# Second weights and bias rows of an expert mixture issued by another engine

## The diff under test

`w2` and `b2` are no longer issued by SyncE but by ScalarE, on ScalarE's own queue, under a new semaphore `v_loaded`. ScalarE issues tile 0's pair before its first copy, the pairs of tiles 1 and 2 after it, and the pair of tile j+3 after gelu(j+1) and the copy of tile j+2, once VectorE has read the result of down(j). SyncE keeps the rows and `w1`. TensorE waits for `w1` alone before `up`, and for `w2` and `b2` before `down`.

```diff
@@ embed_attend_experts0
+        v_loaded = [sem(f"v_loaded{b}") for b in range(NW)]
@@ SyncE, load_weights(j)
                     sp.dma_start(w1[b], M.dram["w1_0"][bass.ds(e, 1)].rearrange("a p n -> (a p) n")).then_inc(w_loaded[b], 16)
-                    if j >= NW:
-                        sp.wait_ge(ye_based, j - NW + 1)
-                    sp.dma_start(w2[b], M.dram["w2_0"][bass.ds(e, 1)].rearrange("a p n -> (a p) n")).then_inc(w_loaded[b], 16)
-                    sp.dma_start(b2[b][:, :], M.dram["b2_0"][bass.ds(e, 1), :].rearrange("a n -> (a n)").partition_broadcast(128)
-                                 ).then_inc(w_loaded[b], 16)
@@ ScalarE
+                def load_down(j):
+                    e, b = act.value_load(table[0:1, 0, j:j + 1], min_val=0, max_val=E0 - 1), j % NW
+                    if j >= NW:
+                        act.wait_ge(ye_based, j - NW + 1)
+                    act.dma_start(w2[b], M.dram["w2_0"][bass.ds(e, 1)].rearrange("a p n -> (a p) n")).then_inc(v_loaded[b], 16)
+                    act.dma_start(b2[b][:, :], M.dram["b2_0"][bass.ds(e, 1), :].rearrange("a n -> (a n)").partition_broadcast(128)
+                                  ).then_inc(v_loaded[b], 16)
+
+                act.wait_ge(table_ready, 1)
+                load_down(0)
                 copy_xe(0)
+                load_down(1)
+                load_down(2)
                 gelu(0)
                 copy_xe(1)
                 for j in range(TILES0):
@@
                         gelu(j + 1)
                     if j + 2 < TILES0:
                         copy_xe(j + 2)
+                    if j + NW < TILES0:
+                        load_down(j + NW)
@@ TensorE, up(j)
-                    pe.wait_ge(w_loaded[j % NW], 48 * (j // NW + 1))
+                    pe.wait_ge(w_loaded[j % NW], 16 * (j // NW + 1))
@@ TensorE, down(j)
+                    pe.wait_ge(v_loaded[j % NW], 32 * (j // NW + 1))
```

## The computation

```
# x: tokens x 256, w1: 8 x 256 x 1024, b1: 8 x 1024, w2: 8 x 1024 x 256, b2: 8 x 256
chosen, weight = top_2_experts(x @ gate_w)
for each token and each of its 2 experts e:
    hid = gelu(x @ w1[e] + b1[e])
    h[token] += weight * (hid @ w2[e] + b2[e])
```

## Baseline

| | |
|---|---|
| time, median of 3 | 1599.92 us |
| profiled execution, its own time | 1597.43 us |
| its span | 1595.5 us |
| TensorE busy (PE) | 1242.8 us, 78% |
| VectorE (DVE) | 726.7 us, 46% |
| ScalarE (ACT) | 540.2 us, 34% |
| GpSimd (POOL) | 390.4 us, 24% |
| `w1`, `w2` products (L1142, L1153) | 102.9 and 93.9 us |
| queue q1 (SyncE's transfers) | 171.76 MB |
| queue q10 | 5.45 MB |

### Profiler output for the unedited kernel

How to read it: one execution, slowest core, us unless ns; L and a number is a source line. 1 busy time by engine, 2 the same in 40 slices (tenths; PEclk the granted TensorE clock), 3 DMA queues, 4 the chain that set the end, 5 groups by cost and what they waited for, 6 DMA issues and landing times. The chain is left out here.

```text
span 1595.5 us, 22082 instructions
## 1 busy us (share of the span) xinstructions
PE 1242.8 (78%) x7258; PEld 999.2 (63%) x7258; DVE 726.7 (46%) x2016; ACT 540.2 (34%) x1440; POOL 390.4 (24%) x275
## 2 busy tenths in 40 slices
PE   4999993899994888759576662948898887499993
PEld 3888872888883555534254452726777776498882
DVE  3776752000103778724565551533566565122223
ACT  4444441323331344434211041424443443133331
POOL 1000133111111111000000034041156547455452
PEclk8898975999997999959787755957999998799996
DMA  7720015899995400000200033492513113499998
GB/s 238 228 78 1 21 30 158 300 309 307 309 287 160 149 1 1 1 0 1 84 0 0 0 104 84 127 299 84 154 45 77 47 48 77 117 292 298 286 299 177
DMA packets 136803, 210.51 MB, mean 132 GB/s; under 512 B 34678, under 2 KB 108203, under 8 KB 129400
## 3 DMA queue, kind: packets, MB, share of 16 engines
q1 hardware_dynamic: 91430, 171.76, 33.4%
q0 software_dynamic: 40064, 31.94, 10.5%
q10 hardware_dynamic: 5202, 5.45, 1.0%
HBM read 137.98 MB, written 70.83 MB: 131 GB/s over the span
## 5 line engine op out<-in xcount | busy, mean ns | idle before, releaser
L2590 POOL DMA_INDIRECT slots_x<-d_rows,d_idx x88 | 119.2, 1354 | 74.6 <-DVE d_idx L2481 48.3
L2602 POOL DMA_INDIRECT sum<-yT,d_rows x64 | 99.0, 1546 | 104.7 <-ACT yT L2748 104.4
L2989 PE MATMUL bank<-d_eT,d_wgu 128*96 128x128 f32 x1024 | 123.6, 274 | 0.8 <-ACT d_eT L2735 0.8
L2989 PEld LDWEIGHTS bank<-d_eT,d_wgu 128*96 128x96 f32 x1024 | 116.4, 164 | 1.5 <-ACT d_eT L2735 1.4
L1142 PE MATMUL bank<-yT,f_big 128*128 128x128 f32 x832 | 102.9, 284 | 17.7 <-DMA f_b<-in_b 17.0
L1142 PEld LDWEIGHTS bank<-yT,f_big 128*128 128x128 f32 x832 | 98.3, 197 | 27.1 <-DMA f_b<-in_b 26.0
L974 ACT ACTIVATE x<-bank,f_big 128x128 f32<-128x128 f32 x208 | 59.5, 368 | 143.2 <-PE bank L1142 143.2
L820 DVE TENSOR_TENSOR yT<-bank,f_b 128x256 f32<-128x256 f32 x26 | 11.0, 425 | 208.9 <-PE bank L1153 208.9
L2018 POOL DMA_INDIRECT slots<-s_rows,s_idx x22 | 30.2, 1371 | 296.6 <-DVE s_idx L1933 290.6
L2562 DVE TENSOR_TENSOR w_tok<-w_tok,bank 96x256 f32<-96x256 f32 x64 | 26.7, 417 | 155.1 <-ACT w_tok L2742 155.1
L1153 PE MATMUL bank<-f_big,x 128*128 128x256 f32 x416 | 93.9, 379 | 0.0
(11 more groups left out here) (485 smaller groups left out, 2888.2 us busy)
## 6 DMA issues: line engine op xcount, KB each, us to landing
f_big<-in_w SPq DMA_DIRECT2D x26, 1028.0 KB, 8.4
f_big<-in_w SPq DMA_DIRECT2D x26, 1024.0 KB, 5.7
d_wgu<-in_gu SPq DMA_DIRECT2D x64, 384.0 KB, 4.8
d_wd<-in_down SPq DMA_DIRECT2D x64, 192.0 KB, 6.0
slots<-zero SPq DMA_DIRECT2D x9, 1161.0 KB, 11.3
slots<-zero SPq DMA_DIRECT2D x1, 10368.0 KB, 32.0
slots_x<-zero SPq DMA_DIRECT2D x1, 10272.0 KB, 40.7
d_rows<-slots_x SPq DMA_DIRECT2D x64, 160.5 KB, 3.9
```

Of the source, the lines that this page charges most:

```text
L2590: nc.gpsimd.indirect_dma_start(out=M.dram["slots_x"], out_offset=bass.IndirectOffsetOnAxis(ap=idx[:, i, k:k + 1], axis=0), in_=rows[:, i, ...
L2602: nc.gpsimd.indirect_dma_start(out=M.dram[f"sum{e % NY}"], out_offset=bass.IndirectOffsetOnAxis(ap=xe[e % NB][:, D + E3:RW].bitcast(I32), ...
L2989: last = mm(M.bank[EGU[b]][0:FH, f * CAP:(f + 1) * CAP], wgu[e % NB][:, k, f * FH:(f + 1) * FH], eT[b][:, k, :], start=(k == 0), stop=(k = ...
```

## Timing with the edit

Run time went up by 1.6%.

The kernel after takes 1625.13 us (median of 4, 1624.64 to 1634.96), against 1602.09 us for the kernel before, measured beside it. The ratio is 1.0165, with a 95% interval of 1.0114 to 1.0216: slower, by 1.6%, and outside the range of the prediction. The profiled execution took 1624.77 us.

A forecast was written before the change was run, and what follows sets the result against it. TensorE, the DMA engines and GpSimd's adding transfers were taken to run close to one pace. Of TensorE's 17.0 us of waits about 8 could be won, 4 given back: a gain of about 4 us, 1596 us, range 1586 to 1607.

The forecast's parts named there:

- A faster TensorE runs ahead of the adding transfers: Mixture's tiles: GpSimd's adding transfers, 8.2 us a tile, would lag behind TensorE, only part made up when the loads stop.
- the term of 4 us: Mixture's tiles: 4 of the 8 us won given back to the adding transfers' longer lag and to delays of ScalarE.
- The sum: Mixture's tiles: of 17.0 us about 8 can be had, 4 given back, a gain of about 4 us, 1596 us.
- TensorE loses 17.0 us to the last of the three weight transfers: TensorE in the mixture: 19 waits, 17.0 us in all, are all that the change can remove directly.
- about 8 of the 17.0 us can be won before they are full: DMA engines over roughly 200 us of tiles: at a busy share of 0.96, about 8 us can be won.
- the case I gave a chance of 0.17: Slower by over 0.5%: with two weight queues each adding transfer lands 0.6 us later, 13 us over 22 tiles, 1613 us.
- ScalarE has 1.6 us for its two issues: ScalarE, between VectorE's operation and the next gelu: 1.6 us are free for two issues, with little left over.

## Review

### Why the prediction was wrong

- **Main cause.** The change lets TensorE run faster than GpSimd's adding transfers can follow, with three result buffers and six buffers of token rows between them. When these are used up, the landing of one adding transfer releases one tile's worth of rows, weights and result together with the next adding transfer. That transfer shares the burst with the loads, and the DMA engines stand idle until it lands. A tile takes 11.14 us in this beat (366.90 to 489.49 us), where it took 8.23 us before, and the stage is 34.2 us longer in the profile. What shows it: with 8 result buffers and 11 buffers of rows the changed kernel takes 1577.9 us instead of 1625.13 us, while the same buffers leave the kernel before at 1599.2 us. With adding transfers of 16 rows instead of 128 (the other rows are left out) the change gains 13.2 us (1572.59 against 1585.83 us).
- **A faster TensorE runs ahead of the adding transfers, its lag grows, and 4 us are given back for it and for delays of ScalarE.** This is the step on which the time went wrong. That the lag would matter was named, but the term of 4 us measured some 47 us: the changed kernel took 1625.13 us with the short supply of buffers and 1577.9 us with enough of them (the kernel before 1602.09 and 1597.61 us beside them). The sum kept the chain at 8.2 us a tile and held the lag to be its only price. At 8.2 us against TensorE's 7.25 us the three result buffers would have lasted for most of the 26 tiles. They were used up after 11, because the chain itself slowed down: to 9.99 us a tile while TensorE still had no gap, then to 11.14 us. Left out was that the loads wait for the same landings and so meet the next adding transfer. With 9 and with 11 buffers of token rows the chain took 8.65 and 9.07 us a tile for as long as the result buffers lasted.
- **TensorE loses 17.0 us to the last of the three weight transfers, and that is all that the change can remove directly.** Right at first: from 300 to 340 us TensorE had no gap, and a tile took 7.25 us. It was paid back in the beat, where TensorE waited 33.6 us for first weights.
- **The DMA engines are busy for 0.96 of the time at some 310 GB/s, so about 8 of the 17.0 us can be won before they are full.** This step failed too, in the other direction. The busy share was no ceiling of the rate: from 273 to 300 us the kernel after moved 381 GB/s. With enough buffers the stage ran at 336 to 347 GB/s with no gap on TensorE, and the change gained 1.4% against the kernel before. The Trainium skill, page "DMA: Bandwidth & Descriptors", section "Anatomy of one DMA — SWDGE (gpsimd) path", fits the time of a transfer issued by GpSimd with a fixed part and a rate of 436 bytes per nanosecond. The 381 GB/s of the kernel after lie below that rate, and single slices of 0.63 us at 448 and 469 GB/s above it.
- **Two weight queues leave each adding transfer a smaller part of the DMA engines; each lands 0.6 us later, 1613 us.** The direction of the case I gave a chance of 0.17, but mostly by another cause, so it is no success of that reasoning. With everything on one queue and only TensorE's wait split, the kernel took 1619.31 us, against 1625.13 us with the second queue. Landings took a median of 7.4 us before, 9.1 us with the split wait on one queue, and 10.1 us with two queues. The queue may add to it, but the runs' ranges (1618.78 to 1627.14 and 1624.64 to 1634.96 us) overlap, so its share of the time isn't settled. The Trainium skill, same page, section "Queues, rings and completion order", says that each DMA engine takes turns between the queues with work, a packet at a time. The rise of the landing times from 9.1 to 10.1 us agrees with that. It agrees as well with the loads being issued still closer together, within 1.1 us of each other instead of 2.2 us, and no run separates the two.
- **ScalarE has 1.6 us for its two issues, so it loses little.** Right as long as no result buffer was waited for: the first gelu of a tile waited 4.11 us for TensorE after ScalarE's last work, as in the kernel before at its shortest. It does not hold beyond that. In the changed kernel with nine buffers of token rows, ScalarE stood before its issue of second weights until VectorE had its landing, and seven gelus waited 55.6 us in all. What this cost by itself stays open.

### What to carry to other kernels

Before a wait is taken from the fastest engine, write down the pace of every serial chain that it feeds and how many tiles the buffers between them hold. If the engine becomes faster than the chain, the buffers only delay the moment at which the chain sets the pace. When one completion then releases the loads as well as the next link of the chain, the chain itself gets slower than it was, so the kernel can end behind where it began. The remedy that worked here was more buffers, so that the lag can be carried to the end of the stage, where each link takes about 4.5 us instead of 9.

### What the runs showed of the hardware

- A DMA busy share of 0.9 and more does not mean that the rate is at its limit. Shares of 0.95 and 0.99 stood beside 316 and 310 GB/s in the kernel before, and 1.02 beside 381 GB/s in the kernel after, of the same kinds of transfers.
- An adding transfer of 128 KB through GpSimd took from one start to the next 4.2 to 4.6 us with no loads beside it, 8.2 us beside loads spread over the tile on one queue, 9.07 us beside loads on two queues without a pause, and 10.0 us (one queue) to 11.1 us (two queues) when it was issued together with one tile's worth of loads, though in that case the DMA engines were busy for only 0.70 to 0.78 of the time.
- An adding transfer of 16 rows landed hardly sooner beside loads than one of 128 rows: a median of 7.0 us after its issue against 7.4 us, with all loads on one queue in both. So most of its time there was not that of its own bytes.
- TensorE's granted clock fell with the gaps of the beat, from 1.00 of full speed (300 to 340 us) to 0.85 (380 to 420 us): after a wait of 3.4 us for first weights, a tile's first products took 6.52 instead of 3.84 us, at a granted clock of 0.57 (399.80 to 406.30 us). The landings set the beat, so this lay mostly beside the path: with only the wait split and a clock of 0.98 (340 to 480 us) a tile still took 10.0 us. Whether it adds to the 11.1 us of the kernel after isn't shown.
